# Linear map half a body ahead, both sign parts added by VectorE, h2 turned at steps 9 and 10 in two banks

**Profiler page.** The page is one execution under the profiler, slowest core; times in us unless marked ns, Lnnn a source line. Parts: engine busy times, 40 slices in busy tenths (PEclk is TensorE's granted clock), DMA queues, the critical chain, the costliest instruction groups (busy, mean ns, idle before and its releaser), DMA issues.

```text
span 460.0 us, 5946 instructions
## 1 busy us (share of the span) xinstructions
PE 444.9 (97%) x2080; PEld 317.9 (69%) x2080; DVE 314.0 (68%) x491; ACT 311.2 (68%) x387; POOL 4.1 (1%) x13
## 2 busy tenths in 40 slices
PE   7988899999999999999999999899999999999996
PEld 2465677777777777777777777678787887644443
DVE  1565875757575757575757685677665575789986
ACT  2788758586858585768576766677677667556652
POOL 0100000000000000000000000000000000000000
PEclk9899999999999999999999999999999999999999
DMA  7999999999999999999999999999999997923334
GB/s 286 416 416 418 414 419 379 414 371 417 371 426 396 421 368 421 369 420 375 426 407 420 401 421 372 419 378 410 390 422 380 337 388 299 360 94 143 160 155 184
DMA packets 30110, 166.54 MB, mean 362 GB/s; under 512 B 5619, under 2 KB 6003, under 8 KB 13684
## 3 DMA queue, kind: packets, MB, share of 16 engines
q1 hardware_dynamic: 26242, 153.09, 83.1%
q10 hardware_dynamic: 3826, 12.97, 7.4%
HBM read 153.46 MB, written 12.58 MB: 361 GB/s over the span
## 4 chain that ended last, share of the span: by engine, by line
PE 86%; DMA 7%; DVE 3%; issue 2%; ACT 1%; ACTq 1%; DVEq 0%
PE dif L450 24%; PE lin L474 11%; PE lin L475 11%; PE lin L476 11%; DMA ring_i<-in_mask 6%; PE ab L385 5%; PE dif L602 5%; PE ab L430 3%; PE lin L602 3%; PE ab L423 3%; PE ab L602 2%; PE dif L376 2%; PE ab L399 1%; PE ab L406 1%; PE dif L586 1%
## 5 line engine op out<-in xcount | busy, mean ns | idle before, releaser
L649 ACT ACTIVATE ring<-ring_i 128x1024 fp32r<-128x1024 int32 x161 | 162.9, 1051 | 42.5 <-DMA ring_i<-in_mask 41.9
L450 PE MATMUL dif<-ring,xs 128*128 128x512 f32 x504 | 170.7, 420 | 7.6 <-ACT ring L649 4.3
L450 PEld LDWEIGHTS dif<-ring,xs 128*128 128x128 f32 x504 | 87.6, 189 | 34.0 <-ACT ring L649 9.1
L475 PE MATMUL lin<-w_lo,xw 128*128 128x512 f32 x240 | 94.2, 393 | 0.0
L474 PE MATMUL lin<-w_hi,xw 128*128 128x512 f32 x240 | 94.2, 392 | 0.0
L476 PE MATMUL lin<-w_hi,xs 128*128 128x512 f32 x240 | 94.0, 392 | 0.0
L933 DVE TENSOR_SCALAR ring<-ring_i 128x1024 fp32r<-128x1024 int32 x95 | 63.9, 685 | 2.1 <-DMA ring_i<-in_mask 1.4
L476 PEld LDWEIGHTS lin<-w_hi,xs 128*128 128x128 f32 x240 | 45.1, 188 | 10.3
L475 PEld LDWEIGHTS lin<-w_lo,xw 128*128 128x128 f32 x240 | 45.0, 188 | 10.3
L474 PEld LDWEIGHTS lin<-w_hi,xw 128*128 128x128 f32 x240 | 45.1, 188 | 10.2
L940 DVE SCALAR_TENSOR_TENSOR h2t<-dif,const,h2t 64x1024 f32<-64x1024 f32 x31 | 39.7, 1280 | 6.2 <-ACT h2t L663 5.7
(11 more groups left out here) (154 smaller groups left out, 482.3 us busy)
## 6 DMA issues: line engine op xcount, KB each, us to landing
ring_i<-in_mask SPq DMA_DIRECT2D x128, 1024.0 KB, 8.8
w_raw<-in_w2t SPq DMA_DIRECT2D x8, 512.0 KB, 11.2
back<-x_scratch SPq DMA_DIRECT2D x8, 512.0 KB, 7.2
out<-back SPq DMA_DIRECT2D x8, 512.0 KB, 2.6
x_keep<-in_x ACTq DMA_DIRECT2D x7, 512.0 KB, 8.4
x_odd<-in_x ACTq DMA_DIRECT2D x7, 512.0 KB, 8.0
out<-x_keep SPq DMA_DIRECT2D x7, 512.0 KB, 2.6
x_scratch<-x_odd ACTq DMA_DIRECT2D x6, 512.0 KB, 7.7
```

What stands on the lines that cost most here:

```text
L450: mm = pe.matmul(dif[par][:, i, :], lhs, ring[:, t % R, i * HALF:(i + 1) * HALF], start=(c == 0), stop=(c == KC - 1))
L475: pe.matmul(lin[:, i, :], xw[:, k, :], w_lo[:, k, cols], start=False, stop=False)
L649: nc.scalar.activation(ring[:, t % R, :], ring_i[:, t % R, :], ACT.Copy, scale=2.0, bias=-1.0)\
```

**Starting point.**

| | us |
|---|---|
| time, median of 3 runs (460.98 to 462.68) | 461.45 |
| profiled execution: its own time / its span | 461.75 / 460.0 |
| TensorE busy, of the span | 444.9 (97%) |
| VectorE busy / ScalarE busy | 314.0 / 311.2 |
| TensorE busy in 20 to 60 us | 33.80 of 40 |
| TensorE busy in 150 to 200 us, 200 to 250 us | 50.00 of 50, each |
| one conversion on VectorE (L933) / on ScalarE (L649) | 0.685 / 1.051 |
| DMA: moved over the span / mean rate | 166.5 MB / 362 GB/s |

**Reference program.**

```
x  = x + attn(cond(x))            # cond: per-sample 64x64 matrix; attn: autocorrelation, top 6, softmax, shifts
h2 = x @ W.T + b + (x @ (2*mask - 1)) * coeff[sample]     # mask: (32, 1024, 1024) int32
x  = x + (round(h2 / s) @ w_int.T) * (s * w_scale) + bias  # s = max|h2| / 127, over all of h2
```

**Patch.** The linear map of a pair starts at step 13 of the pair before it (four halves there, twelve at steps 0 to 8 of its own). ScalarE evacuates its two banks to h2 at step 9. VectorE then adds the signed sum of each sample from `dif` in two instructions, one for each row part, where ScalarE wrote one part and VectorE added the other and then the linear map. h2 of the preceding pair is turned at steps 9 and 10, in two banks. Weights are loaded and split earlier in the first pair, and which chunks VectorE converts changes; the last pair loses its order of its own.

```diff
+FIRST_LINEAR = (0, 1, 1, 1, 2, 1, 2, 2, 1, 2, 2, 1, 0, 0, 0, 0)
+OWN_LINEAR = (1, 2, 1, 2, 1, 2, 1, 1, 1, 0, 0, 0, 0, 0, 0, 0)
+AHEAD_LINEAR = (0, 0, 0, 0, 0, 0, 0, 0, 0, 0, 0, 0, 0, 1, 1, 2)
-DVE_STEPS = (1, 3, 4, 12, 13, 15)
+DVE_STEPS = (1, 3, 4, 6, 12, 13)
...
 SyncE, before the first pair
             load_mask(1)
+            load_w(2)
             load_mask(2)
-            load_w(2)
+            load_w(3)
             load_mask(3)
-            load_w(3)
+            load_w(4)
             load_mask(4)
+            load_w(5)
+            load_w(6)
...
 TensorE
             def linear(p, h):
                 k, i = HALVES[h]
-                if k == 0:
-                    wait(pe, h2_sb, 2 * p - 1 + i)
+                if h == 0:
+                    wait(pe, lin_sb, p)
                 if h % 8 == 0:
                     pe.wait_ge(xw_sb, 2 * p + h // 8 + 1)
+                    pe.wait_ge(xt_lo_sb, 2 * p + h // 8 + 1)
...
-                    if s == 6 and o >= 0:
+                    if s == 9 and o >= 0:
                         if n < PAIRS:
                             pe.wait_ge(sq_sb, n + 1)
                         transpose_h2(o, 0, 1)
+                    if s == 10 and o >= 0:
+                        if n < PAIRS:
+                            pe.wait_ge(flag_sb, n + 1)
+                        transpose_h2(o, 1, 0)
...
-                    if s == 8 and o >= 0:
-                        pe.wait_ge(ht_sb, 2 * o + 1)
-                        transpose_h2(o, 1, 1)
                     if s == 11 and n < PAIRS:
                         transpose_x1(n)
...
+                    if s == 12 and p == LAST:
+                        transpose_last_h2()
...
 ScalarE
+            def evac_linear(p):
+                act.wait_ge(lin_mm, p + 1)
...
+                nc.scalar.activation(h2_of(p).rearrange("p (n c) -> p n c", n=2), lin[:], ACT.Copy).then_inc(lin_sb, 1)
...
+                    if s == (12 if p == 0 else 9):
+                        evac_linear(p)
                     if s == 12 and n < PAIRS:
-                        xt_high(n)
+                        for half in range(2):
+                            xt_high(n, half)
+                            side_by_side(n, half)
...
 VectorE
-            def both_parts(b):
-                dve.wait_ge(dif_sb, b + 1)
-                r = rows_of(b % 2)
+            def add_difference(b):
+                dve.wait_ge(lin_sb, b // 2 + 1)
+                dve.wait_ge(sign_used, KC * b + KC)
+                r, other_rows = rows_of(b % 2), rows_of(1 - b % 2)
                 part = h2_of(b // 2)[r, :].rearrange("p (n c) -> p n c", n=2)
                 nc.vector.scalar_tensor_tensor(out=part, in0=dif[b % 2][r], scalar=const[r, b:b + 1], in1=part,
+                                               op0=ALU.mult, op1=ALU.add).then_inc(own_sb, 1)
+                dve.wait_ge(own_sb, b + 1)
+                nc.vector.scalar_tensor_tensor(out=part, in0=dif[b % 2][other_rows], scalar=const[r, b:b + 1], in1=part,
                                                op0=ALU.mult, op1=ALU.add).then_inc(s_sb, 1)
...
-                    if s == 0 and 0 <= o < LAST - 1:
-                        both_parts(2 * p - 1)
+                    if s == 0 and o >= 0:
+                        add_difference(2 * p - 1)
                     if p > 0 or s + LEAD > SIGNS_AHEAD + 1:
                         convert(STEPS * p + s + LEAD)
-                    if s == 2 and o >= 0:
-                        add_linear(o, 0)
-                    if s == (4 if p < LAST else 2) and o >= 0:
-                        add_linear(o, 1)
...
+                    if s == 5 and o >= 1:
+                        abs_max(o - 1)
                     if s == 7 and n < PAIRS:
                         screen(n)
-                    if s == 7 and o >= 0:
-                        evac_h2(o, 0, 1)
                     if s == 8 and n < PAIRS:
                         make_x1(n)
-                    if s == 9 and o >= 0:
-                        evac_h2(o, 1, 1)
-                    if s == 10:
-                        both_parts(2 * p)
-                    if s == 11 and o >= 0:
+                    if s == 10 and o >= 0:
+                        evac_h2(o, 0, 1)
+                        evac_h2(o, 1, 0)
+                    if s == 10 and p > 0:
+                        add_difference(2 * p)
+                    if s == 11 and p == LAST:
                         abs_max(o)
                     if s == 12 and n < PAIRS:
                         xt_low(n)
```

More of the change, by code:

```diff
@@ L53 @@
 KEEP = 0.8
-HALVES = ((0, 0), (1, 0), (0, 1), (1, 1), (2, 0), (2, 1), (3, 0), (3, 1),
-          (4, 0), (4, 1), (5, 0), (6, 0), (7, 0), (5, 1), (6, 1), (7, 1))
-LOW_DONE = HALVES.index((7, 0))
-DVE_STEPS = (1, 3, 4, 12, 13, 15)
-DVE_FIRST = (1, 3, 5, 13, 15)
+HALVES = tuple((k, i) for k in range(KC) for i in range(2))
+FIRST_LINEAR = (0, 1, 1, 1, 2, 1, 2, 2, 1, 2, 2, 1, 0, 0, 0, 0)
+OWN_LINEAR = (1, 2, 1, 2, 1, 2, 1, 1, 1, 0, 0, 0, 0, 0, 0, 0)
+AHEAD_LINEAR = (0, 0, 0, 0, 0, 0, 0, 0, 0, 0, 0, 0, 0, 1, 1, 2)
+DVE_STEPS = (1, 3, 4, 6, 12, 13)
+DVE_FIRST = (1, 3, 5, 8, 12, 13)
 SIGNS_AHEAD = 4
@@ L91, in by_dve @@
 def by_dve(t):
+    if t >= CHUNKS - 2:
+        return t == CHUNKS - 1
+    if t == 1:
+        return True
     return (t - LEAD) % STEPS in (DVE_STEPS if t >= STEPS + LEAD else DVE_FIRST)
@@ L103, in linear_halves @@
 def linear_halves(p, s):
[L105 to L116, removed]
+    own = FIRST_LINEAR if p == 0 else OWN_LINEAR
+    first = sum(own[:s]) + (sum(AHEAD_LINEAR) if p > 0 else 0)
+    halves = [(p, first + j) for j in range(own[s])]
+    if p < LAST:
+        halves += [(p + 1, sum(AHEAD_LINEAR[:s]) + j) for j in range(AHEAD_LINEAR[s])]
+    return halves
 LAST_PARTS = (slice(0, HALF), slice(HALF, HALF + QT), slice(HALF + QT, L))
@@ L262, in adaln_attn_ffn @@
         odd_stored = sem("odd_stored")
-        bias_late_in = sem("bias_late_in")
+        bias_late_in, last_mask_in = sem("bias_late_in"), sem("last_mask_in")
         late_stored = [sem(f"late_stored{i}") for i in range(len(LATE_STORED))]
@@ L271, in adaln_attn_ffn @@
             sem, ["row_mm", "y_mm", "dt_mm", "f_mm", "corr_mm", "flag_mm", "xt_mm", "ht_mm"])
[L272 to L277, removed]
+        sign_used, lin_mm, last_t, mm_done, last_mm = map(sem, ["sign_used", "lin_mm", "last_t", "mm_done", "last_mm"])
+        y_sb, dt_sb, sq_sb, exp_sb, xt_hi_sb, xw_sb, act_sign, lin_sb, w_hi_act = map(
+            sem, ["y_sb", "dt_sb", "sq_sb", "exp_sb", "xt_hi_sb", "xw_sb", "act_sign", "lin_sb", "w_hi_act"])
         last_dif_act, wq_act, first_rnd, rnd_sb, acc_sb, last_acc = map(
@@ L286, in adaln_attn_ffn @@
                   "xb_sb", "general"])
[L287 to L290, removed]
+        xt_lo_sb, dve_sign, own_sb, s_sb, ht_sb, amax_sb, w_lo_sb = map(
+            sem, ["xt_lo_sb", "dve_sign", "own_sb", "s_sb", "ht_sb", "amax_sb", "w_lo_sb"])
+        rows_sb, last_dif_dve, wq_dve, amax_row_sb, sc_sb, scales = map(
+            sem, ["rows_sb", "last_dif_dve", "wq_dve", "amax_row_sb", "sc_sb", "scales"])
         own_rnd, first_low, first_q, low_sb, q_sb, scaled_sb, res_sb, last_scaled, last_res = map(
             sem, ["own_rnd", "first_low", "first_q", "low_sb", "q_sb", "scaled_sb", "res_sb", "last_scaled", "last_res"])
-        pool_const, ones_sb, w_hi_pool, zero_rows, amax_all_sb = map(
-            sem, ["pool_const", "ones_sb", "w_hi_pool", "zero_rows", "amax_all_sb"])
+        pool_const, ones_sb, w_hi_pool, amax_all_sb = map(
+            sem, ["pool_const", "ones_sb", "w_hi_pool", "amax_all_sb"])
         def high_done(k):
@@ L308, in load_mask @@
                 i = 2 * u % R
+                if u == CHUNKS // 2 - 1:
+                    sp.dma_start(ring_i[:, i, :], mask_units[u][:, 0, :]).then_inc(mask_in[u % (R // 2)], 16)
+                    sp.dma_start(ring_i[:, i + 1, :], mask_units[u][:, 1, :]).then_inc(last_mask_in, 16)
+                    return
                 sp.dma_start(ring_i[:, i:i + 2, :], mask_units[u]).then_inc(mask_in[u % (R // 2)], 16)
@@ L341, in _ @@
                         load_mask(t // 2)
-                    if p == 0 and s in (1, 3, 5, 7):
-                        load_w(4 + s // 2)
+                    if p == 0 and s == 1:
+                        load_w(7)
                     if s == 2 and m < PAIRS:
@@ L355, in _ @@
                         sp.dma_start(bias_late[:], consts[:, 0:L].broadcast_to([P, L])).then_inc(bias_late_in, 16)
-            sp.wait_ge(last_lin, 2)
+            sp.wait_ge(lin_mm, PAIRS)
             sp.wait_ge(odd_stored, 16 * len(ODD_STORED))
@@ L426, in transpose_h2 @@
             def transpose_h2(o, half, bank):
-                pe.wait_ge(h2_sb, 2 * o + 2)
+                pe.wait_ge(s_sb, 2 * o + 2)
                 for c in range(4):
@@ L431, in transpose_h2, with transpose_last_h2 @@
                 mm.then_inc(ht_mm, 1)
+            def transpose_last_h2():
+                pe.wait_ge(s_sb, B - 1)
```

(145 more changed lines are left out.)

**Effect.** Change in run time: +12.6%.

The changed kernel takes 519.27 us (median of 5 runs, 519.05 to 521.36) against 461.45 us before: ratio 1.1256, 95% interval 1.1227 to 1.1285. It is 57.8 us slower. The profiled execution took 521.36 us, with a span of 519.6 us; the other four runs have spans of 517.3 to 517.5 us.

A forecast was written before the change was run, and what follows sets the result against it. The prediction took TensorE, never idle in the middle, as the bound, held up by VectorE's in-order chain: 461.5 + 50.4 (pairs) - 4 (start) + 1 (end) = 509 us, range 492 to 519.

The forecast's parts named there:

- the pairs: Pairs 1 to 14: TensorE waits about 3.6 us in each, adding 50.4 us in the forecast's sum.
- the start: Between 20 and 60 us: nine more linear halves fill TensorE's idle time waiting for masks, winning back some 4 us.
- the end: End of the kernel: the last transposes wait for VectorE's additions, costing 1 us more.
- TensorE never idles in the middle, so each wait there is paid in full: Middle of the kernel: TensorE is busy 50.00 us of each 50, so any wait there adds its full length.
- VectorE's chain takes 7.8 us, TensorE's work 4.2, a wait of 3.6 us a pair: Steps 8 to 13, after the count: VectorE's ordered work outlasts TensorE's; the wait falls at x1's transposes and step 13.

**Why the direction and the mechanism held and the size was off.**

The main cause: in the changed kernel VectorE has, between the count of the screen and the first linear half of the next pair, a list of seven entries that it takes in order, 7.96 us long, and TensorE has only about 4.2 us of its own to do there (five differences of 0.46 us, sixteen transposes of 0.11 us and the count), since its linear halves moved out of steps 9 to 12. TensorE, which was busy nearly all the time before, loses 3.54 us in each pair (26.60 against 23.06 us from count to count). The number that shows it: with the two additions of the first sample moved behind xt_low (VectorE's part of xs), and nothing else, the kernel took 501.0 instead of 519.3 us and the wait for xs fell from 22.7 to 0.5 us; with further entries of VectorE's and ScalarE's lists reordered, and two linear halves back at steps 9 and 10, it took 481.8 us at 23.79 us a pair. Over 13 pairs, and corrected for moved halves, that is 43.3 us of loss cut to 7.7.

Against the forecast's sum, which put 47.4 us on the kernel before, the two profiled spans differ by 59.6 us: the pairs came to 46.8 us (50.4 forecast), the start to a loss of 4.1 (4 won forecast), the end to 8.7 (1 forecast).

Point by point:

- *TensorE never idles in the middle, so each wait there is paid in full.* Right for most pairs. Two of the 13 pairs before were longer than 23.06 us all the same, 24.93 and 24.40 us; these 3.2 us were not paid again, so 13 waits of 3.54 us made 43.3 us and not 46.
- *VectorE's chain takes 7.8 us, TensorE's work 4.2, a wait of 3.6 us a pair.* Right: 7.96 us and 3.54 us. It split as said, 1.26 us at the transposes of x1 and 1.70 us at step 13 by the profile; the other 0.58 us stand in no listed wait. The rule used is that VectorE does not pass over a waiting or long entry; the Trainium skill, PSUM — Partial Sum Buffer, Engine vs sequencer instructions, says the same: "ScalarE/VectorE/GpSimdE queues are strict FIFO." The trace agrees: xt_low had its input at 235.88 us and started at 237.52, behind an addition and a conversion.
- *At the start the moved halves win back some 4 us.* This step failed, and with the next one it carried the time out of the range. The start lost 4.1 us instead: a term off by 8 us. The waits for masks did go: before, five of them in this stretch took 5.4 us, after there is none. But the forecast filled them with linear halves and did not ask what those halves wait for. In the first pair they need the split weights, and VectorE splits weight chunk 6 behind the sum x1:

```profile
41.36 1.23 DVE L868 TENSOR_TENSOR x_late<-x_late,y 128x1024 f32<-128x1024 f32 x1 [0.91 <-DVE flag L851]
...
42.83 2.36 DVE L925 TENSOR_TENSOR w_lo<-w_raw,w_hi 128x1024 fp32r<-128x1024 f32 x2 [0.25 <-DVE x_late L868]
44.20 0.47 PE L482 MATMUL lin<-w_hi,xw 128*128 128x512 f32 x1 [2.59 <-DVE w_lo L925]
```

  After that wait of 2.59 us the matmuls start 0.43 us apart instead of 0.23, until 48 us. Part of the start's loss is of this execution: its first difference came at 25.93 us (20.31 before), and its span is 2 us longer than that of the other runs. But five further kernels, which load and split the weights of the first pair in the same order, lost 1.6 to 4.4 us there too, and TensorE waited 4.4 to 7.2 us for split weights. Their longest such wait, 2.1 to 4.0 us, is for chunk 5, whose split stands in VectorE's list behind a conversion that waits for its mask. With the additions moved and nothing else:

```profile
34.34 0.69 DVE L894 TENSOR_SCALAR ring<-ring_i 128x1024 fp32r<-128x1024 int32 x1 [3.32 <-DMA ring_i<-in_mask]
34.95 1.22 DVE L925 TENSOR_TENSOR w_lo<-w_raw,w_hi 128x1024 fp32r<-128x1024 f32 x1
...
36.32 0.47 PE L482 MATMUL lin<-w_hi,xw 128*128 128x512 f32 x1 [3.83 <-DVE w_lo L925]
```

  So the wait for masks came back through VectorE's list. Whether another order of this list wins the start was not tried.
- *At the end the last transposes wait for the additions: 1 us more.* That wait is there, 1.34 us (L444), but as the price of the end it failed as well: 12.2 us, of which 3.5 are pair 14's share as in the other pairs, so 8.7 against 1. Three things were left out: ScalarE's evacuation of pair 14 waits for the sum x1 of the last pair, and its conversions stand behind it; the last conversion stands behind VectorE's evacuations and maxima; and behind the last difference there is a longer way to the integer products, in part at a lower clock. The rows, in the order of time:

```profile
418.10 1.02 ACT L633 ACTIVATE h2t<-lin 128x1024 f32<-128x1024 f32 x1 [4.65 <-DVEq L872]
...
420.12 1.22 PE L464 MATMUL dif<-ring,xs 128*128 128x512 f32 x2 [2.24 <-ACT ring L620]
...
445.19 1.09 PE L444 MATMUL ab<-eye,h2t 128*128 128x128 f32 x8 [1.34 <-DVE h2t L905]
...
448.95 0.73 PE L464 MATMUL dif<-ring,xs 128*128 128x512 f32 x2 [1.75 <-DVE ring L894]
...
450.46 3.39 PE L548 MATMUL lin<-both_rows,last_dif 128*128 128x64 f32 x16 [0.78 <-ACT last_dif L714]
```

  The first of the three adds little: TensorE's wait of 2.24 us stands in place of the two waits of the other pairs, and the first ahead half comes 8.35 us behind the count where it is 7.96 elsewhere. With the lists reordered so that pair 14 has no such wait, the end still lost 9.2 us. The third is the largest. From the end of the last difference to the first integer product it is 10.2 us (449.68 to 459.91) where it was 6.0 before (394.26 to 400.30), at a granted clock of 0.67 against 1.00. The 16 small products of L548 took 3.39 us where they took 2.05, and 19 matmuls that only keep TensorE busy took 6.00 us where 20 took 4.48; the first integer product's input was ready 2.2 us before it started (0.3 before). With the additions moved and h2 turned at steps 6 and 7, the clock was up again by then (start and end, length, busy us and count of PE, PEld, DVE, ACT, POOL, granted clock, DMA share, GB/s):

```profile
440.00:444.00 4.00, 3.18 (x22) 2.52 (x24) 2.55 (x6) 3.97 (x5) 0.04 (x1) 1.00 1.01 412
```

  There the small products took 1.97 us and the whole way 6.9 us. So about 3.3 of the 4.2 us are the clock, and the other 0.9 us the copy to last_dif, under which TensorE still had matmuls before and now waits (0.78 us). What the waits of 1.34 and 1.75 us cost was not tried.
- *The range.* 492 to 519 us missed 519.27. Its upper end lies 10 us above the sum; the start and the end came out 15.8 us above their terms, and that the time still fell close to the end of the range is in part luck, since the pairs came out 3.6 us below theirs.

That the linear map starts half a body early is not the main cost: with this undone alone, the kernel took 532.8 us, and the wait for xt_low moved one step on; with it in place and the lists reordered, a pair took 23.79 us.

**What to carry to other kernels.**

On an engine that takes its list in order, price a change by the list between the event that frees it and the entry that the bottleneck waits for, and do so for every engine in that stretch: here VectorE's list was found and ScalarE's was not, and removing the first wait twice only uncovered the next. Work on the bottleneck engine that seems free to move is also what covers the others' latency; when it leaves a stretch, ask what was hidden behind it. Judge the first and the last turn of a loop by their own diff, since the waits there are others; here the holes at the end cost the clock as well.

**What the runs showed of the hardware.**

Waits of 1.3 and 1.7 us in each pair, for 345 us, left TensorE's clock alone, and other holes did not. Stretches of the changed kernel (columns as above; the granted clock stands behind POOL):

```profile
70.80:415.70 344.90, 307.24 (x1419) 228.04 (x1418) 218.44 (x311) 194.00 (x260) 0.00 (x0) 1.00 0.92 349
```

```profile
44.00:48.00 4.00, 3.80 (x10) 3.01 (x11) 1.79 (x3) 0.00 (x0) 0.00 (x0) 0.57 0.27 113
...
416.00:420.00 4.00, 1.88 (x12) 1.35 (x11) 3.18 (x5) 1.90 (x3) 0.00 (x0) 1.00 1.01 410
420.00:424.00 4.00, 3.88 (x14) 3.41 (x15) 3.14 (x4) 3.91 (x8) 0.00 (x0) 0.57 0.52 178
...
440.00:450.00 10.00, 6.12 (x31) 3.79 (x29) 7.83 (x10) 5.08 (x6) 0.00 (x0) 1.00 1.01 396
450.00:454.00 4.00, 3.39 (x16) 3.37 (x18) 1.37 (x4) 4.00 (x5) 0.00 (x0) 0.59 0.92 367
```

Each fall to about 0.57 (mostly the lower level, 1.2 GHz, with some time at 2.4) follows a stretch in which TensorE did little: a wait of 2.59 us, 1.88 us busy of 4, and 6.12 busy of 10. From matmul to matmul it is 0.43 us at the lower level and 0.23 at the upper. The Trainium skill, TensorE: Matmul & The Clock Gate, Part 1, puts it as "the default state is throttled, and activity releases the throttle"; the rows agree in that each fall came after little work. Not every such stretch brought one: in the kernel before, TensorE was busy 2.04 us of the 4 from 44 to 48 us and the clock stayed at 1.00, and in the kernel with the start ahead undone three waits in a pair, 1.0 to 1.3, 0.89 and 0.68 us, were followed by a fall in five of 13 pairs and by none in the other eight.
